# Attention rounds: the last diagonal block of each value product as one full-precision matmul instead of three split ones

**Trace summary.** The page is one execution under the profiler, slowest core; times in us unless marked ns, Lnnn a source line. Parts: engine busy times, 40 slices in busy tenths (PEclk is TensorE's granted clock), DMA queues, the critical chain, the costliest instruction groups (busy, mean ns, idle before and its releaser), DMA issues.

```text
span 688.8 us, 13702 instructions
## 1 busy us (share of the span) xinstructions
PE 662.7 (96%) x4309; PEld 594.3 (86%) x4309; DVE 521.9 (76%) x1301; ACT 384.1 (56%) x845; POOL 191.2 (28%) x307
## 2 busy tenths in 40 slices
PE   7988999999999999999999999999999797999997
PEld 4867798889889898988898898989897777999996
DVE  5889678777787867786777777677867988577773
ACT  4766637655683667376546755683767563133222
POOL 3212304201330232033113302320252472243213
PEclk9999999999999999999999999999999899999999
DMA  9400100010010001000100010100042029557330
GB/s 301 165 17 23 45 0 17 24 43 1 30 44 6 0 30 49 0 15 23 42 0 15 23 42 0 30 20 0 0 129 64 1 91 184 94 185 106 63 62 16
DMA packets 40277, 34.44 MB, mean 50 GB/s; under 512 B 5011, under 2 KB 38963, under 8 KB 40115
## 3 DMA queue, kind: packets, MB, share of 16 engines
q1 hardware_dynamic: 40242, 34.02, 19.5%
HBM read 24.04 MB, written 9.96 MB: 49 GB/s over the span
## 4 chain that ended last, share of the span: by engine, by line
PE 77%; DVE 11%; issue 5%; ACT 5%; POOL 1%; DMA 1%; DVEq 0%; SPq 0%; ACTq 0%
PE gp L1526 10%; PE gp L1528 9%; PE gp L1527 9%; PE tp L1532 9%; PE sc L1584 4%; PE sc L1586 4%; PE sc L1583 4%; PE sc L1894 4%; PE gp L1532 3%; PE sc L1528 3%; PE sc L1527 3%; PE sc L1526 3%; PE sc L1647 2%; PE tp L1659 2%; DVE sc L1201 2%
## 5 line engine op out<-in xcount | busy, mean ns | idle before, releaser
L726 POOL TENSOR_SCALAR prob<-prob,rinv 128x1024 f32<-128x1024 f32 (+7 forms) x128 | 96.3, 755 | 218.9 <-DVE rinv L1206 218.9
L898 ACT ACTIVATE prob<-sc,nmax 128x1024 f32<-128x1024 f32 (+7 forms) x128 | 95.5, 746 | 82.0 <-DVE nmax L1201 81.9
L1532 PE MATMUL tp<-ident,prob 128*128 128x128 f32 x576 | 86.1, 276 | 2.3 <-DVE pT1l L1214 1.5
L1532 PEld LDWEIGHTS tp<-ident,prob 128*128 128x128 f32 x576 | 66.9, 140 | 16.8 <-DVE pT1l L1214 7.2
L1201 DVE CUSTOM_DVE_ANT_1 sc<-sc,mask 128x1024 f32<-128x1024 f32 (+1 forms) x64 | 65.9, 1030 | 17.3 <-PE sc L1586 16.8
L1214 DVE TENSOR_TENSOR pT1l<-tp,pT1h 128x512 fp32r<-128x512 f32 (+3 forms) x128 | 69.2, 582 | 2.9 <-ACT pT1h L907 2.0
L907 ACT ACTIVATE pT1h<-tp 128x512 fp32r<-128x512 f32 (+3 forms) x128 | 59.6, 521 | 15.0 <-PE tp L1532 15.0
L1526 PE MATMUL gp<-pT1h,vh 128*128 128x512 f32 (+2 forms) x128 | 49.0, 383 | 0.0
L1527 PE MATMUL gp<-pT1l,vh 128*128 128x512 f32 (+2 forms) x128 | 46.0, 359 | 0.0
L1528 PE MATMUL gp<-pT1h,vl 128*128 128x512 f32 (+2 forms) x128 | 45.9, 359 | 0.0
L907 ACT ACTIVATE pT0h<-tp 128x512 fp32r<-128x512 f32 (+1 forms) x64 | 27.4, 438 | 25.1 <-PE tp L1532 23.3
(11 more groups left out here) (539 smaller groups left out, 2060.7 us busy)
## 6 DMA issues: line engine op xcount, KB each, us to landing
qk_scratch<-stagh SPq DMA_DIRECT2D x16, 256.0 KB, 3.1
st_q<-qk_scratch SPq DMA_DIRECT2D x16, 192.0 KB, 5.2
st_k<-qk_scratch SPq DMA_DIRECT2D x16, 192.0 KB, 5.1
raw_k<-in_L_attn_W_K_dram SPq DMA_DIRECT2D x8, 256.0 KB, 2.8
raw_q<-in_L_attn_W_Q_dram SPq DMA_DIRECT2D x8, 256.0 KB, 2.7
raw_v<-in_L_attn_W_V_dram SPq DMA_DIRECT2D x8, 256.0 KB, 3.1
raw_q<-in_L_attn_W_O_dram SPq DMA_DIRECT2D x8, 256.0 KB, 2.6
qk_scratch<-stagl SPq DMA_DIRECT2D x8, 256.0 KB, 3.3
```

The source lines that it names most:

```text
L726: nc.gpsimd.tensor_scalar(prob[s % 4][:, 0:w], prob[s % 4][:, 0:w], rinv[:, s % 4:s % 4 + 1], 1.0, ALU.mult, ALU.mult).then_inc(pn_done, 1)
L898: nc.scalar.activation(prob_view(prob[s % 4], TILE[s]), score_view(sc[s % 2], TILE[s]), ACT.Exp, scale=-1.0, bias=nmax[:, s % 4:s % 4 + 1] ...
L1532: last = nc.tensor.transpose(g[:, k * P:(k + 1) * P], b, idn)
```

**Timings so far.**

| | before |
|---|---|
| time, median of 3 | 690.49 us |
| profiled execution, its time | 690.53 us |
| its span | 688.8 us |
| TensorE matmul (PE) busy | 662.7 us (96%), 4309 instructions |
| VectorE (DVE) busy | 521.9 us (76%) |
| ScalarE (ACT) busy | 384.1 us (56%) |
| GpSimd (POOL) busy | 191.2 us (28%) |
| granted TensorE clock, mean | 0.992 |

**Computes.**

```python
scores = jnp.einsum('biph,biqh->biqp', k, q)
mask = jnp.tril(jnp.ones((pos, pos), dtype=x.dtype))
masked = scores * mask - jnp.float32(10000000000.0) * (1.0 - mask)
attn = jax.nn.softmax(masked / jnp.sqrt(jnp.float32(d_head)), axis=-1)
z = jnp.einsum('biqp,biph->biqh', attn, v)
...
out = jnp.einsum('df,bqf->bqd', W_O, z_flat)
```

**Modification.** The last key block of each chunk is no longer split. ScalarE copies its transposed probabilities (128x128, `p_whole[c]`) and the values of that block for both heads (128x256, `v_whole[c]`) out of PSUM as float32, and one full-precision matmul over 128 columns takes the place of the three over 256. The split copies of these blocks are left out, except that V1's are still made whole. The memsets of the zero columns, their semaphore and the wait for it are gone, and some buffers of the first round are placed anew.

```diff
+        v_whole, p_whole = [], []
+        for c in range(2):
+            at = vv_place + ((1 - c) * NT + NT - 1) * 2 * DH * 4
+            v_whole.append(Memory(nc, at, at + 2 * DH * 4).take(f"v_whole{c}", [P, 2 * DH]))
+            at = late + c * 2 * 4 * CH * 4 + ((4 * c + 3) * CH + 3 * P) * 4
+            p_whole.append(Memory(nc, at, at + P * 4).take(f"p_whole{c}", [P, P]))
...
                 c = int(name[1])
-                return [t[:, 2 * c:2 * c + 2, :] for t in vv]
+                return [t[:, 2 * c:2 * c + (1 if c == NCH * 2 - 1 else 2), :] for t in vv]
...
-            for n_ in range(2):
-                nc.gpsimd.memset(pT[1][n_][:, 7, 2 * P:3 * P].bitcast(F32), 0.0).then_inc(zero_done, 1)
-                nc.gpsimd.memset(pT[0][n_][:, 3, 2 * P:3 * P].bitcast(F32), 0.0).then_inc(zero_done, 1)
-
...
                     dst = place(name)[0]
+                    if name in ("V1", "V3"):
+                        nc.scalar.activation(v_whole[int(name[1]) // 2][:], r.bank(name)[:, 2 * P:4 * P], ACT.Copy)
...
                     q = (i % 4) * P
+                    if 4 * b + 3 == i:
+                        w = 3
+                        nc.scalar.activation(p_whole[b][:], tp[(TG[s] + b) % 2][:, 3 * P:4 * P], ACT.Copy)
...
             def low_p(u, s):
                 i = TILE[s]
                 for b in range(TG[s + 1] - TG[s]):
-                    w = min(4, i + 1 - 4 * b)
+                    w = 3 if 4 * b + 3 == i else min(4, i + 1 - 4 * b)
...
                 for j in range(j0, j1):
-                    q = min(max(0, j - 4 * c) * P, 2 * P)
+                    q = max(0, j - 4 * c) * P
+                    if j == J - 1:
+                        last = mm(g[:, q:], v_whole[c][:, a * P:(a + 1) * P], p_whole[c][:], start=False, stop=True)
+                        continue
                     last = three(g[:, q:], [v[:, j, a * P:(a + 1) * P] for v in vv], [v[:, j, q:] for v in pT[c]],
-                                 j == 0, j == J - 1)
+                                 j == 0, False)
...
-            pe.wait_ge(zero_done, 4)
             heads(0, first_round)
```

More of the change, by code:

```diff
@@ L169, in transformer_kernel @@
         zT = [[m.take(f"zT{a}{n}", [P, TOK], F32R) for n in "hl"] for a in range(2)]
[L172 to L175, removed]
+        v_whole, p_whole = [], []
[4 more added lines that the diff above has]
+            p_whole.append(Memory(nc, at, at + P * 4).take(f"p_whole{c}", [P, P]))
+        m0 = Memory(nc, late, pT1_place)
         raw_l1a = m0.take("raw_l1a", [P, 6, D])
-        m0 = Memory(nc, zero_at[0][1], zero_at[1][0])
         raw_l1b = m0.take("raw_l1b", [P, 2, D])
         junk = m0.take("junk", [P, F], BF16)
-        m0 = Memory(nc, zero_at[1][1], zero_at[2][0])
+        m0 = Memory(nc, pT1_place, zT_place)
         xn = m0.take("xn", [P, NT, D])
@@ L292, in transformer_kernel @@
         xn_out, raw1_out, tern1_out, out_done = [sem(name) for name in ("xn_out", "raw1_out", "tern1_out", "out_done")]
-        const_pool, consts1, zero_done, dve_step, pool_step, pool_waits, dve_waits = [
-            sem(name) for name in "const_pool consts1 zero_done dve_step pool_step pool_waits dve_waits".split()]
+        const_pool, consts1, dve_step, pool_step, pool_waits, dve_waits = [
+            sem(name) for name in "const_pool consts1 dve_step pool_step pool_waits dve_waits".split()]
         xvar_done, xbias_done, xn_act, xn_done, absum_done, scales_done, tern_done = [
```

**After the run.** The edit saved 0.59% of the run time.

The changed kernel takes 686.84 us (median of 5 runs, 686.15 to 687.09) against 690.49 us before (now the median of 5 runs, 690.17 to 692.39): ratio 0.9941, 95% interval 0.9927 to 0.9956, 3.65 us less. The profiled execution has a span of 685.4 us against 688.8 us.

The account below looks back on a forecast made before the run. TensorE was taken to bound the attention rounds, busy for all but 0.04 us of a 64 us round. 690.5 - 4.2 (TensorE saving) + 2.0 (charges of 0.9 and 1.1) = 688.3 us, range 686.2 to 690.8.

Parts of the forecast that it names:

- the charge for ScalarE and the lost saving: Attention rounds: 0.9 us for the first and 1.1 us for the seven others, 2.0 us in the sum.
- The price of the full-precision matmul: Value products: 0.226 us for the pair replaces 0.36 us; four products in eight rounds save 4.2 us of TensorE.
- The product whose saving is lost: Product near 319 us loses its saving because VectorE and ScalarE pace the round; part of the 1.1 us charge.
- The 1.1 us that the forecast charged to the seven later rounds: Charge for ScalarE's added copies in the seven rounds after the first, including the saving lost near 319 us.
- ScalarE's copies: Per round: about 0.17 us per diagonal group, V1 0.39, V3 0.19; 1.3 us, 10 us over eight, mostly in idle time.
- way to slower: Copies ahead of VectorE's and the transposes' semaphore put 6.5 us on the path against 4.2 saved: 692.8 us; slower 0.14.
- the 0.9 us charged: First attention round: charge for the added ScalarE copies, as that round has still more ScalarE work.
- VectorE gets shorter work: Attention rounds: VectorE's work shrinks; no size was given and no term entered the sum.

**Why the prediction held, and where its steps were off.**

The forecast was 688.3 us, within 686.2 to 690.8, and most likely faster; measured were 686.84 us. The direction and the range held, the gain was 3.65 us where 2.2 us were forecast. That the range held is in part luck: VectorE's shorter copies, worth about 2 us, were left out, and the charge for ScalarE and the lost saving was about 0.6 us too high, both toward a smaller gain. The measured time lies 0.64 us from the range's lower end.

**The main cause.** TensorE sets the pace of the attention rounds, and the last block of each value product got 0.13 us shorter. With this matmul alone in the old kernel, a middle round took 63.82 us instead of 64.20 and the kernel 0.9962 of its time (0.9943 to 0.9981); with the old TensorE work put back into the new kernel a round took 63.94 us instead of 63.53. That is 0.4 of the 0.67 us that the change brings a round. The other 0.26 us come from VectorE's narrower copy of the low parts: with only that copy at its old width again, the new kernel's round took 63.79 us. ScalarE's new copies cost about 0.03 us a round.

**The price of the full-precision matmul: right.** The forecast put what TensorE saves in eight rounds at 4.2 us (its own 32 x 0.134 us is 4.3). The price of the new matmul was read from layer 1 as two instructions of 0.113 us; measured were 0.23 us for the pair against 0.36 us for the three float32r matmuls over 256 columns. The Trainium skill, FP8 and Floating Point Precision, section TensorE Precision Notes, says that true FP32 takes four passes through the array. The trace agrees: 0.23 us are twice what a 256-column float32r matmul takes (0.12 us), so 4 x 128 columns against the 3 x 256 of before.

**The product whose saving is lost: right in place, but only a part of a lump sum.** The prediction said that one of the four products of a round, the one near 319 us, pays less, because VectorE and ScalarE pace the round there. In the run with the new matmul alone the transposes behind it started 0.14 us earlier and then waited for VectorE's copy of the narrowest tile, 0.96 us for eight instead of 0.82. That is 0.13 us a round, 1 us in eight, of the 4.2 us. The 1.1 us that the forecast charged to the seven later rounds is about this loss (7 x 0.13 = 0.9 us) and what ScalarE's copies cost (7 x 0.03 = 0.2 us), but it did not say how much was meant for which.

**ScalarE's copies: mis-sized.** The prediction counted 1.3 us more ScalarE work a round, 10 us in all, and built its way to slower on it. The profile shows 0.47 us more busy time a round. The durations of neighbouring copies overlap: one of 0.28 us moves the next start by 0.16 us, and the copy behind it shrinks by 0.11 us, so a diagonal group costs ScalarE about 0.05 us and not 0.17. The Trainium skill, ScalarE: Activation LUTs, section What ACT_TABLE_LOAD costs, says that back-to-back ACTIVATEs overlap by about 93 ns; in this trace it is 0.12 us (0.28 less 0.16). With the copy of the transposed probabilities made twice, a middle round grew by 0.03 us only, from 63.53 to 63.56. In the first round the copies do cost something: its head 0 took 22.98 us against 22.66 before. It took 22.66 us with the new matmul and the old copies, and 23.12 with the copy made twice. So 0.32 us come with the new copies, of the 0.9 us charged.

**VectorE's shorter copies: the step that failed.** "VectorE gets shorter work" stood in the prediction without a value, as work off the path, because TensorE was busy for all but 0.04 us of the round. But that busy time counts each transpose at its modelled 0.28 us while the next starts after 0.11, so waits of 0.1 to 0.2 us vanish in it. The row that shows one is the merged row of seven transposes with 1.15 us before and 1.01 after. From the first of them to the next matmul it is 0.90 us before and 0.77 after. They wait twice a round for the end of VectorE's copy of the widest tile's diagonal group, which the change narrows by 0.13 us: 0.26 us a round, about 2 us in eight, as the run with the wide copy measured.

**The sum again.** In a middle round it is 4 x 0.13 for the matmuls, less 0.13 where VectorE paces, plus 2 x 0.13 for VectorE's copy: 0.65 against 0.67 us measured. The first round gave 0.47 us. In the one profiled execution 0.73 us were lost at the start, where the last part of the input took 5.85 us to land against 5.11. Whether the change has a part in that is open: in the profiles of the three runs with the changed kernel's start of the program it was 6.0, 6.2 and 4.8 us, in the one with the old start 5.3 us.

**What to carry to other kernels.**

A busy TensorE in the profile is no proof that it never waits: compare the distances between starts with those of an undisturbed row of the same instructions. A group that takes longer hides a wait, and what it waits for may be on the path; narrow or widen that piece of work to see what it is worth. Price small ScalarE or VectorE instructions by the distance of starts in a row, not by their durations. For a block that needs full precision and few columns, one float32 matmul over its own 128 columns can beat three split ones padded to 256: here 0.23 against 0.36 us. Other widths were not measured.

**What the hardware showed beside this.**

Behind the attention rounds TensorE's granted clock falls. In the kernel before, it is 1.00 from 535 to 545 us, with TensorE busy 8.91 of the 10 us; from 545 to 555 us it is 0.66 of full speed, that is partly at 1.2 and partly at 2.4 GHz, with TensorE busy 6.91 of the 10 us. How much of a stretch is slow is not the same in each execution. Counted from the start of the last round, the same 10 us had 0.66 in the changed kernel's profile and 0.83 in that with the doubled copies, which has the same layer 1. The logits of layer 1, before and after, in the timeline of TensorE:

```profile
553.48 0.76 PE L1820 MATMUL sc<-x2Th,gT 128*128 128x512 f32 x1
554.04 0.51 PE L1820 MATMUL sc<-x2Tl,gT 128*128 128x512 f32 x1
554.39 0.39 PE L1820 MATMUL sc<-x2Th,gT 128*128 128x512 f32 x1
554.62 0.39 PE L1820 MATMUL sc<-x2Tl,gT 128*128 128x512 f32 x1
554.85 0.60 PE L1532 MATMUL sc<-ident,lgT 128*128 128x128 f32 x4
```

```profile
550.10 0.63 PE L1824 MATMUL sc<-x2Tl,gT 128*128 128x512 f32 x1
550.53 0.63 PE L1824 MATMUL sc<-x2Th,gT 128*128 128x512 f32 x1
550.95 0.59 PE L1824 MATMUL sc<-x2Tl,gT 128*128 128x512 f32 x1
551.38 0.60 PE L1534 MATMUL sc<-ident,lgT 128*128 128x128 f32 x4
```

The last two logits take 0.23 us each before and 0.42 us each after; together with the one ahead of them (0.35 and 0.43) that is almost 0.5 us, by which the logits of the changed kernel took longer. From the start of the last round to the end of the span it was 208.86 us in the changed kernel's profile and 207.94 us in that with the doubled copies. Such a difference is a matter of the execution, and it hid a part of the gain in the profiled span; how much of the 0.92 us is the clock's was not measured.
